# Graph attention and expert layer on eight cores: first loads in larger pieces on two queues, column sums of W_seq on ScalarE, own scores turned earlier, VectorE's opening reordered

### What does this kernel compute?

```python
# x (2048, 512), adj (2048, 2048) of 0 and 1, one layer each of:
def reference(x, adj, ...):
    x = x + gnn(layernorm(x), adj, W_seq, a1, a2, W_out, b_out)
    x = x + ffn(layernorm(x)[None], ...)[0]
    return x

def gnn(x, adj, W_seq, a1, a2, W_out, b_out):   # 16 heads of 32
    seq = (x @ W_seq).reshape(N, H, DH)
    score1 = jnp.einsum('nhd,d->hn', seq, a1)
    score2 = jnp.einsum('nhd,d->hn', seq, a2)
    scores = jax.nn.leaky_relu(score1[:, :, None] + score2[:, None, :], negative_slope=0.2)
    scores = scores + (1.0 - adj)[None, :, :] * -65500.0
    attn = jax.nn.softmax(scores, axis=-1)
    hidden = jnp.einsum('hij,jhd->ihd', attn, seq).reshape(N, D_IN)
    return jax.nn.elu(hidden @ W_out + b_out)

def ffn(x, ln_g, ln_b, attn_w, attn_b, ..., w1, b1, w2, b2, next_w, next_b):   # 8 experts, 2048 wide
    x_attn = (layernorm(x) * ln_g + ln_b) @ attn_w + attn_b + x
    g = x_attn.reshape(2, 8, 128, 512)            # fixed expert for each row, no routing
    h = gelu(jnp.einsum('metd,edf->metf', g, w1) + b1)
    y = jnp.einsum('metf,efd->metd', h, w2) + b2
    return gelu(y @ next_w + next_b)
```

### What does the change do?

The two small loads move to ScalarE's queue and W_seq^T comes in two pieces of 512 KB instead of four of 256 KB. The adjacency loads move behind the store of the own scores, between the broadcasts. ScalarE makes W_seq's sums with `accum_out` from W_seq^T; VectorE puts them on diagonals and TensorE turns these into means. TensorE gets matmuls whose result is not used (`warm_up`: 8, 3, 2 and 4 of 512 columns), the own scores are turned before chunk one's squares, and GpSimd does one power ahead. `variances` is split in two, and VectorE's order is new. ScalarE issues the store of the turned scores itself, turns to them ahead of chunk three, and does its first four comparisons ahead of the mask.

```diff
@@ -92,7 +92,8 @@
-        wsum = view(region_g, 40960, F32, 2, D)
+        w_spare = view(region_g, 49152, F32, K, D)
+        w_diag = view(region_g, 43008, F32, K, P)
...
@@ -161,6 +162,8 @@
+        w_colsum = sb("w_colsum", [P, K], F32)
+        pow_first = sb("pow_first", [P, CH], F32)
...
@@ -281,27 +285,23 @@
         @block.sync
         def _(sp):
 
-            sp.dma_start(a_col[:, :], a_cols).then_inc(a_in, 16)
-            sp.dma_start(bias_f, rows[0:3:2].unsqueeze(0)).then_inc(bias_in, 16)
-            for m in range(K):
-                sp.dma_start(wseqT_f[:, m, :], w_seqT[:, m, :]).then_inc(wseqT_in[m], 16)
+            for half in range(2):
+                ms = slice(2 * half, 2 * half + 2)
+                sp.dma_start(wseqT_f[:, ms, :], w_seqT[:, ms, :]).then_inc(wseqT_in[half], 16)
             for half in range(2):
                 ks = slice(2 * half, 2 * half + 2)
                 sp.dma_start(xT_f[0][:, ks], xT[0][:, ks]).then_inc(xT_in[0][half], 16)
             for i in range(1, NCH):
                 sp.dma_start(xT_f[i], xT[i]).then_inc(xT_in[i][0], 16)
             sp.dma_start(wseq_f, w_seq).then_inc(wseq_in, 16)
-            for jb in range(JB):
+
+            sp.wait_ge(s1T_out, 16)
+            sp.wait_ge(xlo_done, 3)
+            for jb, heads in ((0, slice(0, 2)), (1, slice(2, 8))):
+                sp.dma_start(s1_rows[:, heads, :], s1T_dram[heads].partition_broadcast(P)).then_inc(s1_rows_in[jb], 16)
                 js = slice(TB * jb, TB * jb + TB)
                 sp.dma_start(adj_f[:, js, :], adjT[:, js, :]).then_inc(adj_in[jb], 16)
-
-
-            sp.wait_ge(s1T_evac, 1)
-            sp.dma_start(s1T_dram, s1T[0:H, :]).then_inc(s1T_out, 16)
-            sp.wait_ge(s1T_out, 16)
-            sp.wait_ge(xlo_done, 3)
-            for q, heads in ((0, slice(0, 2)), (1, slice(2, 8)), (4, slice(8, H))):
-                sp.dma_start(s1_rows[:, heads, :], s1T_dram[heads].partition_broadcast(P)).then_inc(s1_rows_in[q], 16)
+            sp.dma_start(s1_rows[:, 8:H, :], s1T_dram[8:H].partition_broadcast(P)).then_inc(s1_rows_in[4], 16)
             sp.wait_ge(s1_rows_in[4], 16)
             sp.dma_start(col_vecs[:, :], cols).then_inc(cols_in, 16)
             sp.dma_start(x1[:, :, :], x_own).then_inc(x_res_in, 16)
@@ -363,6 +363,8 @@
                                pattern=[[DH, P // DH]], channel_multiplier=-1).then_inc(blocks_made, 1)
 
 
+            pool.wait_ge(xhi_done, 2)
+            pool.tensor_tensor(pow_first[:, :], ones_mean[:, 0:CH], minus_half[:, :], ALU.pow)
             for i in range(NCH):
                 tiles = slice(CH * i, CH * i + CH)
                 pool.wait_ge(var_step, 4 * i + 4)
@@ -397,19 +399,31 @@
                 return pe.matmul(outp, a_lo, b_hi, start=False, stop=stop, **kw)
 
 
+            def warm_up(n):
+
+                for _ in range(n):
+                    pe.matmul(ps[:, 3, :], ones_u8[:, :].bitcast(F8),
+                              ones_u8[:, :].bitcast(F8).unsqueeze(1).to_broadcast([P, K, P]), start=True, stop=True)
+
+            pe.wait_ge(consts_made, 6)
+            warm_up(8)
             pe.wait_ge(a_made, 4)
             for m in range(K):
-                pe.wait_ge(wseqT_lo_done, m + 1)
+                if m % 2 == 0:
+                    if m:
+                        warm_up(3)
+                    pe.wait_ge(wseqT_lo_done, m // 2 + 1)
                 for k in range(K):
                     part = slice(k * P, (k + 1) * P)
                     last = three(ps_wa[:, k, :, m, :], wseqT_hi[:, m, part], wseqT_lo[:, m, part],
                                  a_hi[:, :, :], a_lo[:, :, :], k == 0 and m == 0, True, skip_group_check=True)
             last.then_inc(wa_made, 1)
-            pe.wait_ge(consts_made, 6)
+            warm_up(2)
             pe.wait_ge(wa_copied, 1)
             for k in range(K):
                 last = pe.matmul(ps[:, 7, 0:2 * H], ones_mean[:, :], wa_f[:, k, :], start=(k == 0), stop=(k == K - 1))
             last.then_inc(wa_mean_done, 1)
+            warm_up(4)
 
             def product(outp, t, w_hi, w_lo, done=None):
 
@@ -445,21 +459,20 @@
                     last = product(ps_sc[i][:, t % CH, :], t, wa_hi, wa_lo)
                 last.then_inc(scores_done, 1)
 
-            for i in range(2):
-                squares(i)
-                scores(i)
-            squares(2)
-
-            pe.wait_ge(s_evac, 1)
+            squares(0)
+            scores(0)
+            pe.wait_ge(w_diag_done, K)
+            pe.matmul(ps[:, 6, :], ones_mean[:, :], w_diag.rearrange("p m c -> p (m c)"), start=True, stop=True)\
+                .then_inc(wmean_done, 1)
+
+            pe.wait_ge(consts_made, 7)
+            pe.wait_ge(s1_scaled, 1)
             for a in range(A):
                 last = pe.transpose(ps[0:H, 7, a * P:(a + 1) * P], s1_own[:, a, :], ident[:, :])
             last.then_inc(s1_turned, 1)
-            scores(2)
-
-            pe.wait_ge(wsum_step, 3)
-            pe.matmul(ps[:, 6, :], ones_mean[:, :], wsum[:, 0, :], start=True, stop=True).then_inc(wmean_done, 1)
-            squares(3)
-            scores(3)
+            for i in range(1, NCH):
+                squares(i)
+                scores(i)
 
 
             def turn_smax():
@@ -742,21 +755,30 @@
                 compare(max(0, sum(1 for x in queue if x[0] <= q) - at[0]))
 
 
+            act.dma_start(a_col[:, :], a_cols).then_inc(a_in, 16)
+            act.dma_start(bias_f, rows[0:3:2].unsqueeze(0)).then_inc(bias_in, 16)
             act.wait_ge(bias_in, 16)
             act.activation(bias_hi[:, :, :], bias_f, ACT.Copy, scale=BS).then_inc(bias_hi_done, 1)
+            for half in range(2):
+                ms = slice(2 * half, 2 * half + 2)
+                act.wait_ge(wseqT_in[half], 16)
+                act.activation(wseqT_hi[:, ms], wseqT_f[:, ms], ACT.Copy, scale=WS).then_inc(wseqT_hi_done, 1)
             for m in range(K):
-                act.wait_ge(wseqT_in[m], 16)
-                act.activation(wseqT_hi[:, m], wseqT_f[:, m], ACT.Copy, scale=WS).then_inc(wseqT_hi_done, 1)
-            for i in range(NCH):
+                act.activation(w_spare[:, m], wseqT_f[:, m], ACT.Copy, accum_out=w_colsum[:, m:m + 1]).then_inc(w_summed, 1)
+            for i in range(3):
                 rows_hi(i)
 
             act.wait_ge(s1_turned, 1)
             act.activation(s1T[0:H, :], ps[0:H, 7, 0:OWN], ACT.Copy).then_inc(s1T_evac, 1)
+            act.wait_ge(s1T_evac, 1)
+            act.dma_start(s1T_dram, s1T[0:H, :]).then_inc(s1T_out, 16)
+            rows_hi(3)
+            value_weights_hi(0)
+            compare(4)
+            value_weights_hi(1)
             act.wait_ge(adj_in[0], 16)
             act.activation(mask_u8[:, 0:TB, :], adj_f[:, 0:TB], ACT.Copy, scale=NEG1).then_inc(mask_made, 1)
-            value_weights_hi(0)
-            value_weights_hi(1)
-            compare(6)
+            compare(2)
             for pair in range(T // 2):
                 values_out(pair, 0)
                 compare(5)
@@ -870,18 +892,18 @@
 
         @block.vector
         def _(dve):
-            def value_weight_sums():
-
+            def mean_diagonals():
+
+                dve.wait_ge(consts_made, 7)
+                for m in range(K):
+                    dve.wait_ge(w_summed, m + 1)
+                    dve.tensor_scalar(w_diag[:, m, :], ident[:, :], w_colsum[:, m:m + 1], None, ALU.mult)\
+                        .then_inc(w_diag_done, 1)
+
+            def centre_value_weights(half):
+
+                part = slice(half * HW, (half + 1) * HW)
                 dve.wait_ge(wseq_in, 16)
-                for i in range(2):
-                    dve.tensor_tensor(wsum[:, i, :], wseq_f[:, 2 * i, :], wseq_f[:, 2 * i + 1, :], ALU.add)\
-                        .then_inc(wsum_step, 1)
-                dve.wait_ge(wsum_step, 2)
-                dve.tensor_tensor(wsum[:, 0, :], wsum[:, 0, :], wsum[:, 1, :], ALU.add).then_inc(wsum_step, 1)
-
-            def centre_value_weights(half):
-
-                part = slice(half * HW, (half + 1) * HW)
                 dve.wait_ge(wmean_done, 1)
                 dve.tensor_tensor(wseq_f[:, :, part], wseq_f[:, :, part], ps[:, 6:7, part].to_broadcast([P, K, HW]),
                                   ALU.subtract).then_inc(w_centred, 1)
@@ -901,14 +923,17 @@
 
             scale2 = (WS * XS) ** 2
 
-            def variances(i):
-
-                tiles = slice(CH * i, CH * i + CH)
+            def square_sums(i):
+
                 dve.wait_ge(squares_done, i + 1)
                 for t in range(CH):
                     dve.scalar_tensor_tensor(diag[:, t, :], ps[:, i, t * P:(t + 1) * P], WS * WS / D, ident[:, :],
                                              ALU.mult, ALU.mult, accum_out=square_sum[:, CH * i + t:CH * i + t + 1])\
                         .then_inc(square_step, 1)
+
+            def variances(i):
+
+                tiles = slice(CH * i, CH * i + CH)
                 dve.wait_ge(scores_done, i + 1)
```

(43 more changed lines are left out.)

### Where does the old version spend its time?

The page is one execution under the profiler, slowest core; times in us unless marked ns, Lnnn a source line. Parts: engine busy times, 40 slices in busy tenths (PEclk is TensorE's granted clock), DMA queues, the critical chain, the costliest instruction groups (busy, mean ns, idle before and its releaser), DMA issues.

```text
span 209.2 us, 6719 instructions; the slowest of 8 cores (206.1 to 209.2 us)
## 1 busy us (share of the span) xinstructions
PE 187.4 (90%) x2938; PEld 161.7 (77%) x2938; DVE 167.1 (80%) x292; ACT 142.8 (68%) x284; POOL 21.2 (10%) x30
## 2 busy tenths in 40 slices
PE   0069797999999998999999989899999999999992
PEld 0059786988888887999989869775448988888850
DVE  1454979898999999999999999858856899990152
ACT  4353644798899999999999999491571996820002
POOL 3000340320000000000000000772410000000000
PEclk9999999999999999999999999999999999999999
DMA  2899993934111000211223235555992500000002
GB/s 32 228 334 329 337 324 69 329 113 132 53 50 53 0 0 17 59 46 46 77 81 96 61 94 114 120 160 161 296 331 96 201 3 0 5 0 0 3 0 100
DMA packets 8417, 23.80 MB, mean 114 GB/s; under 512 B 1202, under 2 KB 3266, under 8 KB 6852
## 3 DMA queue, kind: packets, MB, share of 16 engines
q1 hardware_dynamic: 8388, 23.37, 36.7%
HBM read 22.83 MB, written 0.54 MB: 112 GB/s over the span
## 4 chain that ended last, share of the span: by engine, by line
PE 53%; ACT 22%; DVE 9%; DMA 6%; issue 3%; POOL 2%; SPq 2%; DVEq 0%; POOLq 0%
ACT region_g L734 19%; PE ps L395 15%; PE ps L396 15%; PE ps L397 15%; DMA region_b<-in_xT 6%; PE ps L545 3%; DVE region_x L899 2%; PE ps L549 2%; PE ps L527 1%; POOL ln_r L370 1%; POOL ln_r L384 1%; ACT region_x L708 1%; PE ps L493 1%; SPq L287 1%; DVE region_g L909 1%
## 5 line engine op out<-in xcount | busy, mean ns | idle before, releaser
L734 ACT ACTIVATE region_g<-region_b,big_s 128x256 fp8e4<-128x256 f32 x202 | 82.5, 495 | 1.2 <-DMA region_b<-s1T_dram 1.2
L545 PEld LDWEIGHTS ps<-region_w,region_g 128*128 128x128 fp8e4 x768 | 36.9, 98 | 3.2 <-issue 3.1
L545 PE MATMUL ps<-region_w,region_g 128*128 128x66 f16 x768 | 37.5, 194 | 0.7 <-issue 0.7
L549 PE MATMUL ps<-region_w,mask_u 128*128 128x66 f16 x384 | 37.0, 193 | 1.0 <-issue 1.0
L395 PE MATMUL ps<-region_b,region_g 128*128 128x256 f16 (+1 forms) x144 | 36.0, 261 | 0.3 <-DVE region_b L1223 0.2
L396 PE MATMUL ps<-region_b,region_g 128*128 128x256 f16 (+1 forms) x144 | 36.0, 261 | 0.0
L397 PE MATMUL ps<-region_b,region_g 128*128 128x256 f16 (+1 forms) x144 | 36.0, 261 | 0.0
L396 PE MATMUL ps<-region_a,region_x 128*128 128x256 f16 x128 | 34.9, 273 | 0.0
L397 PE MATMUL ps<-region_a,region_x 128*128 128x256 f16 x128 | 34.9, 273 | 0.0
L395 PE MATMUL ps<-region_a,region_x 128*128 128x256 f16 x128 | 34.9, 273 | 0.0
L549 PEld LDWEIGHTS ps<-region_w,mask_u 128*128 128x128 fp8e4 x384 | 24.7, 97 | 1.1 <-issue 1.1
(11 more groups left out here) (174 smaller groups left out, 410.8 us busy)
## 6 DMA issues: line engine op xcount, KB each, us to landing
region_b<-in_xT SPq DMA_DIRECT2D x3, 1024.0 KB, 15.8
region_g<-in_adjT SPq DMA_DIRECT2D x2, 1024.0 KB, 23.2
region_x<-in_w SPq DMA_DIRECT2D x8, 256.0 KB, 3.1
region_s<-in_w SPq DMA_DIRECT2D x8, 256.0 KB, 4.3
region_s<-in_w SPq DMA_DIRECT2D x2, 1024.0 KB, 6.4
region_g<-in_w_seqT SPq DMA_DIRECT2D x4, 256.0 KB, 6.9
region_b<-in_xT SPq DMA_DIRECT2D x2, 512.0 KB, 9.8
region_g<-in_w_seq SPq DMA_DIRECT2D x1, 1024.0 KB, 20.2
```

Source lines behind the costliest of these rows:

```text
L545: pe.matmul(acc[:, hh * 2 * V1:(hh + 1) * 2 * V1], g_f8[:, 2 * q + hh, j, own], w[:, j, hh, part * 2 * V1:(part + 1) * 2 * V1], start=(fir ...
L549: last = pe.matmul(acc.rearrange("p (h k c) -> p h k c", k=2, c=V1)[:, :, 1, :], mask_f8[:, j, own], w[:, j, :, (2 * part + 1) * V1:(2 * p ...
L734: inst = act.activation(g_f8[:, 2 * q + hh, j, :], s1_rows[:, 2 * q + hh, :], ACT.Relu, bias=big_s2[:, j, 2 * q + hh:2 * q + hh + 1], scal ...
```

### How fast was the old version?

| what | value |
|---|---|
| time, median of 3 | 210.51 us (210.18 to 210.65) |
| profiled execution | 210.93 us |
| its span, slowest core | 209.2 us (cores 206.1 to 209.2) |
| TensorE matmul busy | 187.4 us (90%) |
| VectorE busy | 167.1 us (80%) |
| ScalarE busy | 142.8 us (68%) |
| GpSimd busy | 21.2 us (10%) |
| chain that ended last | PE 53%, ACT 22%, DVE 9%, DMA 6%, issue 3%, POOL 2% |
| 202 comparisons on ScalarE (L734) | 82.5 us, 495 ns each |
| loads of x^T of 1024 KB | 15.8 us from issue to landing (median) |
| loads of W_seq^T of 256 KB | 6.9 us from issue to landing (median) |

### What did the forecast say?

The prediction took the start of values and comparisons to set the time, with TensorE becoming the opening's limit: values 4.0 us sooner, nearly all reaching the end, less 0.3 for later adjacency loads, giving 206.8 us, between 205.2 and 209.0.

### Did it help?

Slower: a run takes 3.8% more time than it did.

The changed kernel takes 219.25 us (median), the kernel before 210.58 us in the same comparison: ratio 1.0378, 95% interval [1.0288, 1.0467]. By the ratio it is 8.0 us slower, and the time lies outside the forecast range of 205.2 to 209.0 us.

A forecast was written before the change was run, and what follows sets the result against it.

The forecast's parts named there:

- About 3 us idle: Opening, near 18 to 22 us: TensorE waits about 3 us for the own scores ahead of chunk one.
- TensorE continuous from about 22: Opening: TensorE works without a break from about 22 us and becomes the limit for the values.
- The useless matmuls should bring 1 to 2 us on chunk zero.: Chunk zero: useless matmuls lift TensorE from 13 matmuls a us to 21, worth 1 to 2 us.
- Larger pieces bring x 1 to 2 us sooner.: Opening loads: larger pieces, issued about 1.2 us earlier, should bring x 1 to 2 us sooner.
- Four matmul blocks later its values begin near 33.5.: End of the opening: TensorE's values begin near 33.5 us instead of 37.5, a gain of 4.0.
- The scores reach DRAM near 25.5, first comparisons start near 30.5.: Scores' store and ScalarE: scores in DRAM near 25.5 us, first comparisons near 30.5 instead of 38.4.
- VectorE's last low part: Last chunk's low part of x on VectorE: predicted at 25.3 to 27.5 us instead of 31.2 to 33.5.
- I take off 0.3 for the adjacency loads that now come later.: Adjacency loads, now later: 0.3 us taken off the gain expected at the end.
- Nothing behind changes its length: Work behind the opening keeps its length, so nearly all of the 4 us gain reaches the end.
- The strongest way to the other side: Own-scores wait slows TensorE, later chunks' squares cost 2.5 us more each, broadcasts collide with loads: 211.5 us; slower had chance 0.07.

### Why was the prediction wrong?

The forecast was 206.8 us, with values starting 4 us sooner; the kernel takes 219.25 us (ratio 1.0378 to before, 8.0 us), with values starting 5.1 us later in the mean of the cores (41.0 instead of 35.9). **The main cause is TensorE's wait for the own scores ahead of chunk one: with that turn moved into the kernel before, and nothing else but ScalarE's matching order, the time went from 211.05 to 215.84 us (ratio 1.0231), and the values started 5.4 us later.** The second is the adjacency loads set between the broadcasts: with them put back ahead of the scores' store the changed kernel took 216.29 us instead of 219.25. By the ratios the two, measured one by one, are 4.9 and 2.7 of the 8.0 us; the second is not clear of the uncertainty by the times alone, and rests on the traces as well. With both put back, together with the small loads and ScalarE's mask and value weights ahead of its comparisons, the kernel took 211.09 us against 211.05. The parts don't simply add: with only the turn and the order of chunk one put back, and the adjacency loads left, the values started 5.4 us sooner and the kernel still took 219.21 us. Which of the others turns that gain into time is open.

- **"About 3 us idle" near 18 to 22 us, TensorE continuous from about 22.** This step failed. The idle time had about the right size, 3.3 us for the own scores on every core, but the place and what follows were missed. Chunk zero's scores ended at 23.1 us in the mean, not at 18, and chunk one's squares started at 27.6, which is 6.5 us later than before. Of these, 3.1 us were there when chunk zero's scores ended (20.0 before), and the gap behind them, 4.5 us instead of 1.2, made the rest. VectorE and GpSimd have to produce the own scores in a row: on core 5 the variances end at 24.2, the power at 27.3, the scaling behind it, and only then the transposes.
- **The power on that path was left out.** GpSimd took 2.9 us for 4 elements a partition, having started 0.2 us behind VectorE's low part of chunk one. It took 1.0 us where VectorE made that part ahead of it and then waited for the result (the changed kernel with the order of chunk one put back), and 1.0 us on one core where it started 0.07 us ahead of the low part. The power done ahead, in the change, took 1.3 us and did not shorten the next one. The Trainium skill, in GPSIMD Engine Reference, Key points, says that GpSimd shares its SBUF interfaces with VectorE and contends with VectorE instructions that have two inputs in SBUF; the trace agrees, since the low part is such an instruction and ends at 26.4 us, 0.9 before the power.
- **The useless matmuls should bring 1 to 2 us on chunk zero.** Missed: they cost more than they bring. They shortened chunk zero's squares to 4.1 us from the 4.9 of the kernel without them, and started them 2.4 us later (17.8 instead of 15.5; 14.0 before the change). Without them the time was no better (218.59 us), since TensorE then stalled for 0.9 to 2.8 us ahead of the values on seven of eight cores. The slow pace came back behind the new wait as well: on core 5 the granted clock read 0.50, 1.2 GHz, from 27.6 to 29.6 us, after TensorE had been idle for 3.3 us.
- **"Larger pieces bring x 1 to 2 us sooner."** The loads of x landed 0.9 to 1.5 us sooner in the mean, so this was nearly right, but the first chunk gained nothing from it: ScalarE started its high part at 12.9 us instead of 11.2, although the data had landed at 10.4 instead of 11.2. The column sums of W_seq, new on ScalarE, stand ahead of it (9.0 to 11.4 us on core 0), and the forecast put them at nothing. The small loads came late on ScalarE's queue: its work on the bias, first in its list, started at 6.1 to 9.0 us instead of 3.8 to 4.2. With those loads back on SyncE's queue it was at 3.8 to 4.9, but the high part still started at 12.7 and the time was 217.62 us, which is not clear of the uncertainty.
- **"Four matmul blocks later its values begin near 33.5."** From TensorE's restart at about 22 us that was 11.5 us for the three chunks left. It took 13.1 us on core 0 (26.3 to 39.4), 1.4 of them the slow pace on chunk one, and 14.2 on core 5 (28.0 to 42.2), with a stall of 1.3 us besides. The work was sized rightly (3.9 us a chunk at full pace), the start and the pace were not.
- **"The scores reach DRAM near 25.5, first comparisons start near 30.5."** Missed: with the transposes late the scores were in DRAM at 29.7 us in the mean, the first broadcast landed at 35.1 (37.9 before), and the first comparisons started at 37.2, 0.7 us sooner than before and not 8. VectorE's last low part started at 32.8 us in the mean, not at 25.3 to 27.5.
- **"I take off 0.3 for the adjacency loads that now come later."** Mis-sized: 2.7 us by the ratios. They make the queues full from 35 to 47 us, and TensorE stalls for 1.3 to 2.9 us, without any wait of its own, on six of eight cores; with the loads put back one such stall of 0.6 us was left behind 40 us. After 2.9 us idle the granted clock on core 5 fell to 0.50 again. What TensorE lacks is its next instructions: all six stalls end with the same matmul in its order, number 476, each 1.3 to 1.5 us after a packet of 16 KB of instructions has landed, and with 17 matmuls taken out of the program stalls still ended with numbers 348 and 476. Why the packet comes late is argued from the full queues (busy for 0.97 of the time, 0.43 with the loads put back), not shown by a run of its own. The Trainium skill, in Runtime: NRT & Kernel Launch, section Instruction fetch mechanics, says that each sequencer fetches its next block of 16 KiB by its own DMA queue and that the cost of a boundary is "mostly hidden"; the packet's size agrees with the trace, and here it was not hidden.
- **What held.** "Nothing behind changes its length": the span behind the first value product is 171.4 us after and 171.3 before on core 0, which has no stall. The strongest way to the other side named this wait, the slow pace and colliding loads, at 211.5 us. It had the direction, with a chance of 0.07, and two of its prices wrong: the slow pace cost 1.1 to 1.6 us on chunk one's squares and nothing on the later ones, instead of 2.5 on each, and the whole was 7.8 us too low.

### What carries over to other kernels?

Before you put a result of another engine in front of independent work on TensorE, add up the whole row of instructions that makes it, and start from the core's own measured end of the work that feeds it: here a row of 4.5 us sat where the old order had other matmuls to do. Moving loads to where they are "not needed yet" can fill the queues just when TensorE runs through short matmuls quickly; look at how full the queues are there, and for stalls that end with the same instruction on every core. After undoing one part of a change that reordered several lists, look for the new wait before you call that part innocent.

### What did the runs show of the hardware?

- The granted clock in the trace fell to 0.50 where TensorE had been idle for 2.9 to 3.3 us, and was back at 1.00 some 3 to 4 us after TensorE had resumed. In the kernel before, TensorE also ran at the slow pace of 13 matmuls in a window of 1 us while the column read 1.00 (core 1, 16.5 to 17.5 us): go by the count of matmuls as well as by the column.
- A power of 4 elements a partition on GpSimd takes 1.0 us with VectorE idle, and 2.9 us when it starts 0.2 us behind VectorE's low part of 128x2048, an instruction of 2.3 us. Started 0.07 us ahead of that same instruction it took 1.0 us. Behind one of 128x1024 (1.2 us) it took 1.85.
- One load of 1 KB, issued on ScalarE's queue at 0.8 us together with SyncE's load of 512 KB, landed at 5.0 to 8.4 us; issued ahead of everything on SyncE's queue at the same time, it landed at 2.5. ScalarE's work on the load of 4 KB behind it started at 6.1 to 9.0 and at 3.8 to 4.2 us.
- TensorE can stall for 1.3 to 2.9 us on nothing that a semaphore shows, with the queues at 0.97 of their time. The stalls end with fixed matmuls in its order (number 348 or 476, 128 apart, in all 30 stalls of these kernels of 0.5 us or more ahead of 47 us), 1.0 to 1.6 us after 16 KB of instructions have landed.
